# GpSimd adds each expert's two halves of exponentials before VectorE sums them

### Which function is being tuned?

```python
logits = (jnp.einsum('tzd,ed->tze', x, phi_w) + phi_b).reshape(t, z, n, p)   # n = 64 experts, p = 32 slots
D = jax.nn.softmax(logits, axis=3)          # over the 32 slots of one expert: the first pass
C = jax.nn.softmax(logits, axis=2)          # over the 64 experts: the second pass
X_tilde = jnp.einsum('tznp,tzd->npd', D, x)
X_tilde = jnp.clip(X_tilde, -33000.0, 65000.0)
...                                          # layer norm, tanh, one matrix for each expert: Y_tilde
Y = jnp.einsum('tznp,npH->tzH', C, Y_tilde)
```

### What does the change do?

GpSimd gets a new instruction for each half: it adds the last sixteen exponentials of each of the 32 experts to the first sixteen, into a new buffer `folded` (128 x 512, one place for each half). VectorE's sum then reads `folded` instead of the 1024 exponentials. GpSimd's order for tile n becomes: fold of the first half, weighing of the second half of tile n-1, low part of the rows of tile n+2, fold of the second half, weighing of the first half. Its loop runs one step longer. VectorE's order is as before, but its sum waits for the fold and no longer for the exponential.

```diff
+            folded = sb("d_folded", [P, 2, SEXPERTS // 2, SLOTS // 2])
...
+                    def fold(n, buf, half):
+                        e = half_of(buf, half)
+                        pool.wait_ge(exp_done, 2 * n + half + 1)
+                        above_zero(pool, total_ready, 2 * n + half - 1)
+                        nc.gpsimd.tensor_tensor(folded[:, half, :, :], e[:, :, 0:SLOTS // 2], e[:, :, SLOTS // 2:], ALU.add)\
+                            .then_inc(folds_made, 1)
+
+                    def weigh(n, buf, half):
+                        e = half_of(buf, half)
+                        pool.wait_ge(inverse_ready, 2 * n + half + 1)
+                        nc.gpsimd.tensor_tensor(e, e, total[:, half, :].unsqueeze(2).to_broadcast([P, SEXPERTS // 2, SLOTS]),
+                                                ALU.mult).then_inc(weights_ready, 1)
+
                     def step(n, buf):
-                        for half in range(2):
-
-                            pool.wait_ge(exp_done, 2 * n + half + 1)
-                            pool.wait_ge(inverse_ready, 2 * n + half + 1)
-                            e = expd3[buf][:, half * HALF:(half + 1) * HALF].rearrange("p (e s) -> p e s", s=SLOTS)
-                            nc.gpsimd.tensor_tensor(e, e, total[:, half, :].unsqueeze(2).to_broadcast([P, SEXPERTS // 2, SLOTS]),
-                                                    ALU.mult).then_inc(weights_ready, 1)
-                            if half == 0 and there(n + 2 if isinstance(n, int) else n):
+                        if there(n):
+                            fold(n, buf, 0)
+                        if there(n - 1 if isinstance(n, int) else n):
+                            weigh(n - 1, (buf + 2) % 3, 1)
+                        if there(n):
+                            if there(n + 2 if isinstance(n, int) else n):
                                 rows_rest(pool, rest, n + 2, (buf + 2) % 3)
-
-                    tiles_in_threes(pool, step, 0)
+                            fold(n, buf, 1)
+                            weigh(n, buf, 0)
+
+                    tiles_in_threes(pool, step, 1)
...
                     def invert(n, buf, half):
                         seen = 2 * n + half
-                        dve.wait_ge(exp_done, seen + 1)
+                        dve.wait_ge(folds_made, seen + 1)
 
                         above_zero(dve, weights_ready, seen - 1)
-                        e = expd3[buf][:, half * HALF:(half + 1) * HALF].rearrange("p (e s) -> p e s", s=SLOTS)
-                        nc.vector.tensor_reduce(total[:, half, :], e, AX.X, ALU.add).then_inc(total_ready, 1)
+                        nc.vector.tensor_reduce(total[:, half, :], folded[:, half, :, :], AX.X, ALU.add).then_inc(total_ready, 1)
```

More of the change, by code:

```diff
@@ L2009, in stage_slots @@
                 sem("d_total_ready"), sem("d_inverse_ready"), sem("d_weights_ready"), sem("d_mixed"))
+            folds_made = sem("d_folds_made")
             slots_made = sem("d_slots_made")
@@ L2058, in _, with half_of @@
                     rows_rest(pool, rest, 1, 1)
-                    def step(n, buf):
-                        for half in range(2):
-                            pool.wait_ge(exp_done, 2 * n + half + 1)
-                            pool.wait_ge(inverse_ready, 2 * n + half + 1)
-                            e = expd3[buf][:, half * HALF:(half + 1) * HALF].rearrange("p (e s) -> p e s", s=SLOTS)
-                            nc.gpsimd.tensor_tensor(e, e, total[:, half, :].unsqueeze(2).to_broadcast([P, SEXPERTS // 2, SLOTS]),
-                                                    ALU.mult).then_inc(weights_ready, 1)
-                            if half == 0 and there(n + 2 if isinstance(n, int) else n):
+                    def half_of(buf, half):
+                        return expd3[buf][:, half * HALF:(half + 1) * HALF].rearrange("p (e s) -> p e s", s=SLOTS)
+                    def fold(n, buf, half):
[9 more added lines that the diff above has]
+                                                ALU.mult).then_inc(weights_ready, 1)
+                    def step(n, buf):
+                        if there(n):
[4 more added lines that the diff above has]
+                            if there(n + 2 if isinstance(n, int) else n):
                                 rows_rest(pool, rest, n + 2, (buf + 2) % 3)
-                    tiles_in_threes(pool, step, 0)
+                            fold(n, buf, 1)
+                            weigh(n, buf, 0)
+                    tiles_in_threes(pool, step, 1)
                     pool.wait_ge(slot_mv, 1)
```

### What does the profiler show before the change?

One profiled execution on the slowest core, in us unless ns is written; L12 is line 12 of the kernel. 1 busy time (PEld: TensorE's weight loads), 2 busy tenths in 40 slices (PEclk: granted clock), 3 DMA queues, 4 the chain that ended last, 5 costly groups with the idle time before them and its releaser, 6 DMA issues. The chain is left out here.

```text
span 4539.2 us, 70998 instructions
## 1 busy us (share of the span) xinstructions
PE 3988.8 (88%) x24296; PEld 2402.1 (53%) x24408; DVE 3214.7 (71%) x4707; ACT 2260.9 (50%) x3512; POOL 1823.0 (40%) x1341
## 2 busy tenths in 40 slices
PE   4888888868995899999999999999977888789999
PEld 1544444546894333333333333333326777679998
DVE  4666666553223677777777777777768999879998
ACT  1545445566662555555555555555542222245554
POOL 1000000036304655555555555555314555434444
PEclk9999999989996899999999999999988999989999
DMA  3222222232321000000000000000010000000000
GB/s 73 30 34 33 31 30 30 44 136 82 103 77 52 5 5 6 6 6 6 5 5 5 5 5 5 5 5 4 1 51 15 0 0 0 1 24 8 8 8 8
DMA packets 87457, 108.77 MB, mean 24 GB/s; under 512 B 14529, under 2 KB 59585, under 8 KB 86593
## 3 DMA queue, kind: packets, MB, share of 16 engines
q1 hardware_dynamic: 78994, 88.34, 8.4%
q0 software_dynamic: 8192, 16.79, 1.3%
HBM read 41.13 MB, written 37.75 MB: 17 GB/s over the span
## 5 line engine op out<-in xcount | busy, mean ns | idle before, releaser
L1718 ACT ACTIVATE c_probs<-c_ps_scores,c_shift,c_key_scale 128x512 f32<-128x512 f32 x1024 | 740.6, 774 | 661.4 <-PE c_ps_scores L1774 661.4
L449 DVE TENSOR_REDUCE a_neg_max<-a_ps_max 128x1 f32<-128x384 f32 (+3 forms) x704 | 428.5, 638 | 265.2 <-PE a_ps_max L580 261.2
L1551 POOL TENSOR_TENSOR c_square<-c_raw 128x512 f32<-128x512 f32 x256 | 287.7, 1124 | 801.7 <-ACT c_raw L1731 801.5
L1774 PE MATMUL c_ps_scores<-c_queries,c_keys 64*128 64x512 f32 x2048 | 580.6, 644 | 15.1 <-issue 15.1
L1788 PE MATMUL c_ps_out<-c_probs,c_v 128*64 128x512 f32 x2048 | 554.7, 620 | 1.2 <-DVE c_outT L1681 1.1
L1558 POOL TENSOR_TENSOR c_inverse<-c_norm,c_power 128x8 f32<-128x8 f32 x256 | 554.4, 2166 | 0.6 <-DVE c_norm L1641 0.6
L1675 DVE RECIPROCAL c_rsum<-c_ps_sum 128x512 f32<-128x512 f32 x128 | 429.8, 3358 | 139.0 <-PE c_ps_sum L1798 137.7
L1774 PEld LDWEIGHTS c_ps_scores<-c_queries,c_keys 64*128 64x128 f32 x2048 | 154.3, 185 | 373.5 <-ACT c_probs L1718 206.3
L511 ACT ACTIVATE a_probs<-a_ps_st 128x768 f32<-128x768 f32 x256 | 207.5, 811 | 284.8 <-PE a_ps_st L593 284.8
L2066 POOL TENSOR_TENSOR d_expd<-d_expd,d_total 128x1024 f32<-128x1024 f32 x128 | 244.7, 1912 | 233.9 <-DVE d_total L2107 233.9
L578 PE MATMUL a_ps_max<-a_heads_k,a_heads_q 128*128 128x128 bf16 (+3 forms) x992 | 270.0, 310 | 69.9 <-DVE a_neg_max L449 37.1
(11 more groups left out here) (277 smaller groups left out, 8509.5 us busy)
## 6 DMA issues: line engine op xcount, KB each, us to landing
a_heads_q<-a_parts_q SPq DMA_DIRECT2D x192, 64.0 KB
a_heads_k<-a_parts_k SPq DMA_DIRECT2D x192, 64.0 KB
b_sorted_rows<-b_nothing SPq DMA_DIRECT2D x46, 256.0 KB, 3.1
b_w_in<-b_sorted_rows SPq DMA_DIRECT2D x46, 256.0 KB, 2.8
routed_given<-b_w_in SPq DMA_DIRECT2D x46, 256.0 KB, 2.0
out_dram<-x_rows SPq DMA_DIRECT2D x64, 64.0 KB, 1.5
b_w_in<-in_w_W SPq DMA_DIRECT2D x1, 2048.0 KB, 10.0
b_w<-in_w_W SPq DMA_DIRECT2D x8, 256.0 KB
```

The costliest lines, as they stand in the source:

```text
L449: nc.vector.tensor_reduce(neg_max[:, qt, h:h + k], ps_max[:, u % 2, 0:k * cols].rearrange("p (h c) -> p h c", c=cols), AX.X, ALU.max, nega ...
L1551: nc.gpsimd.tensor_tensor(square[i % 2][:, :], raw[i % RAWS][:, :], raw[i % RAWS][:, :], ALU.mult).then_inc(square_ready, 1)
L1718: nc.scalar.activation(probs[pair % 2][:, kt, odd, :], ps_scores[:, 2 * half + odd, :], ACT.Exp, bias=shift[:, h:h + 1], scale=key_scale[p ...
L1774: last = mm(ps_scores[:, 2 * half + odd, :], keys[par][own, pair, kt * P:(kt + 1) * P], queries[par][own, pair, :], start=True, stop=True)
```

### How long did it take before?

| what | value |
| --- | --- |
| median of three runs | 4541.85 us |
| the profiled execution's own time | 4541.16 us |
| its span | 4539.2 us |
| busy over the span: TensorE, VectorE, ScalarE, GpSimd | 88%, 71%, 50%, 40% |
| first pass of the slots, first to last sum of the exponentials | 3446.4 to 3938.5 us |
| granted TensorE clock from 3500 to 3950 us | 1.00 |

### Faster or slower?

New time over old: 0.9852, so faster.

The changed kernel takes 4474.94 us (median of four runs, 4472.40 to 4476.94) against 4541.94 us for the kernel before beside it: 67.0 us less, a ratio of 0.9852 with a 95% interval of 0.9838 to 0.9866. The profiled execution took 4472.40 us by itself, with a span of 4470.5 us (before: 4541.16 and 4539.2), so the two traces differ by 68.7 us.

The account below looks back on a forecast made before the run. VectorE was taken to set the first pass's pace, with TensorE and GpSimd close: 3.45 us a half, 0.43 us saved on 128 halves, 55 us, less 1 us for the end. Forecast 4487 us, 8 in 10 between 4473 and 4507.

Parts of the forecast that it names:

- VectorE's part: First pass: VectorE sets the pace; its shortened sum takes 0.53 us off each half, to about 3.35 us.
- The cost of the fold: GpSimd, each half: the fold priced at 1268 ns, like an addition of 512 elements, beside 2.13 us of existing work.
- The strongest way to a slower kernel: Fold costs by the 1024 elements it reads: GpSimd needs 4.04 us a half, time about 4563 us.
- the milder one: GpSimd's fold slowed by strided reads to 1.4 us: a half takes 3.55 us, time about 4500 us.
- The hand-overs: First pass: the next half's peak and subtract, some 2.4 us, cover exponential and fold with a little left.
- a longer end of the pass: End of the first pass: 1 us taken off the 55 us saving.
- the pace of 3.45 us: First pass, each half: three engines at 3.35 to 3.40 us plus small slack in each hand-over; 0.43 us saved.
- perfect overlap: First pass: if all three engines overlap perfectly, TensorE's 3.40 us a half gives about 4480 us.
- TensorE's 3.40 us: First pass: TensorE's work in each half, 87.6% of 3.88 us, unchanged by the change.
- GpSimd's 3.40 us: First pass, each half: GpSimd's 2.13 us (55% of 3.88) plus a fold of 1268 ns.
- The allowance for lock step: First pass, each half: small slack in each hand-over among three engines at 3.35 to 3.40 us, giving 3.45 us.

### Why was the prediction right, and what in it was too cautious?

**The cause.** The kernel is 67 us faster because VectorE sets the pace of the first pass, before the change and after it, and one of its four instructions in each half became 0.533 us shorter: the sum of 1024 exponentials took 1208 ns, that of 512 folded ones takes 675 ns. The pace of a half, the mean time from one of these sums to the next, went from 3.875 to 3.354 us, 66.1 us over the pass. Up to the last half all of the 0.533 us came out (3.894 to 3.360 us); the last half gave 1.05 us back, because VectorE waited 1.50 us there for the last fold. That GpSimd had gone from 54-55% to 99% busy and still was not the limit is shown by a kernel without its fold, in which VectorE summed half the exponentials in as long an instruction: up to the last half its pace was the same 3.360 us. GpSimd's new order is worth nothing alone (4540.94 us against 4540.98), and with the fold in the old order the kernel took 4630.42 us: the order is what makes the fold free.

**VectorE's part was worked out rightly.** The prediction took VectorE as the limit before the change, and gave 3.35 us a half after it if nothing else became the limit; measured, 3.354 us. But it did not forecast that VectorE would stay the limit: it put TensorE and GpSimd just above it, at 3.40 us.

**The cost of the fold was sized rightly.** It was priced by an addition of 512 elements elsewhere in the kernel, 1268 ns, and took 1286 ns. The strongest way to a slower kernel, that the fold would cost by the 1024 elements it reads, as the weighing's 1912 ns, did not come about, nor did the milder one, a fold of 1.4 us. The Trainium skill, GPSIMD Engine Reference, section "Elementwise — side-by-side cycle accounting", gives 4497 ns for an addition of 2048 float32 elements; the trace agrees, with 4501 ns for a subtraction of that shape in this stage, and the fold, a quarter of the size, took 1286 ns.

**The hand-overs were judged rightly.** The prediction said that the sum of a half stands behind the peak and subtract of the next, which covers exponential and fold (2.4 us against 1.06 and 1.29 us in the trace after). In the changed kernel VectorE waited for a fold once, for that of the last half, 1.5 us. The prediction had also taken off 1 us for a longer end of the pass; the last step grew by 1.05 us.

**The mis-sized term is the pace of 3.45 us.** It stood 0.10 us above VectorE's 3.35 us, because TensorE and GpSimd were both given 3.40 us of work and a little was added for three engines in lock step. That made the saving 55 us instead of 67, and "perfect overlap" about 4480 us, which the kernel beats. The measured 4474.94 us lies only 1.9 us above the lower end of the stated range, 4473 us: the way of the change was understood, its size only just within the allowance.

- TensorE's 3.40 us was its busy share, 87.6% of 3.88 us. It is no measure of its work: at a pace of 3.354 us in the changed kernel, and at 3.310 us with VectorE's peak taken over half the slots, TensorE showed 99.4% and kept up, and in a kernel without the fold, with VectorE's peak and sum over half the slots, it did the same matmuls in 3.16 us a half. A reading of this, argued and not tested: in the trace a product of the logits lasts 0.39 us while the next starts 0.23 us after it, so up to 0.16 us of every gap that follows a matmul counts as busy. The Trainium skill, Perfetto Trace Analysis, section "Identifying the Most-Contended Engine", says that matmul busy time is a poor measure of how close TensorE is to its limit, and sends the reader to the share of its peak rate and that of weight loads. The trace agrees with the first half. The weight loads, 76.6% of 3.875 = 2.97 us before, are nearer to 3.16 us than 3.40 is, but lie below it: at a pace of 3.16 us they filled 92%, not 100%.
- GpSimd's 3.40 us was nearer: at 100% busy, with VectorE's peak cut to half its elements, its pace in the middle of the pass (the 13th to the 115th sum) was 3.325 us. Its records overlap by about 0.04 us, so their sum is too much; so do VectorE's, whose four means sum to 3.42 us at a pace of 3.354.
- The allowance for lock step, 0.05 us a half, was not needed: taking the fold away left the pace at 3.360 us up to the last half. In the middle of the pass, where the changed kernel took 3.367 us a half, GpSimd alone could keep 3.325 us and TensorE at least 3.16 us.

What stays open is how far under 3.16 us TensorE's own floor lies, if at all: no run loosened everything around it, and 3.16 us rests on a single run.

### What carries over to other kernels?

Time taken off the engine that sets the pace (here 0.533 us of VectorE's sum) comes out whole until the next engine's floor is reached, so what matters is where those floors are. Read them from stretches in which the engine in question waits for nothing, not from its share of busy time under another's pace; for TensorE that share gave 3.40 us where 3.16 us was enough. And when work moves to a helper whose result the leading engine needs back, give the helper something else to do between its two parts: fold, wait, weigh in one half cost 89 us against the kernel without the fold, the same work shifted by one half gained 67.

### What did the runs show of the hardware?

- Adding on GpSimd costs more per element than weighing by a broadcast operand: 1286 ns for 512 elements against 1915 ns for 1024 (2.5 and 1.9 ns an element, with what an instruction costs by itself). At 2048 elements a subtraction of two full tensors took 4501 ns, the weighing of the second pass 3622 ns. The operations differ too, so whether the broadcast makes the difference is not shown.
- With GpSimd at 99% of the pass, VectorE's four instructions took 1224, 1171, 675 and 353 ns; with it at 63%, in the kernel without the fold, the same four means. No contention between the two engines shows in this stage.
- TensorE's records stretch with the time it has: 99.4% busy at paces of 3.354 and 3.310 us and 100% at 3.16 us, with the clock granted in full (1.00) in all of them.
